# Gating weights of an attention and feed-forward kernel, loaded by blocks of columns

## What was changed

The columns of the gating weights are cut into eight blocks of 256, each with both matrices and all rows, so that block k holds what pieces 2k and 2k+1 of the products read. The host lays the weights out in this order ahead of the launch, so that each block is 128 rows of 2048 consecutive values. The on-chip tile takes the same order, each block has a semaphore of its own, and every second piece of the first period waits for its block. The loads are issued in the steps 2 to 9 of the fill.

```diff
+    WB = 8
...
-        wg8 = sb("wg8", [P, 2, KC, HID], FP8)
+        wg8 = sb("wg8", [P, WB, 2, KC, HID // WB], FP8)
...
-        wg_in, wl_in = sem("wg_in"), sem("wl_in")
+        wg_in = [sem(f"wg_in{i}") for i in range(WB)]
+        wl_in = sem("wl_in")
...
             def load_gating(k):
-                mat, c = k // KC, k % KC
-                pool.dma_start(wg8[:, mat, c, :], w_gating[mat, c * P:(c + 1) * P, :]).then_inc(wg_in, 16)
+                pool.dma_start(wg8[:, k].rearrange("p a c n -> p (a c n)"), w_gating[k]).then_inc(wg_in[k], 16)
...
             for j in range(STEPS):
-                if filled(j - 1):
-                    load_gating(j - 1)
+                if filled(j - 2):
+                    load_gating(j - 2)
...
                 if m == 0:
                     pe.wait_ge(xqT_done, R * (q + 1))
-                    if q == 0:
-                        pe.wait_ge(wg_in, 16 * 2 * KC)
+                if q == 0 and m % 2 == 0:
+                    pe.wait_ge(wg_in[m // 2], 16)
...
-                    mm = nc.tensor.matmul(g_bank[m % 2][:], wg8[:, 0, c, m * P:(m + 1) * P], xqT[q % 2][:, c, :],
+                    mm = nc.tensor.matmul(g_bank[m % 2][:], wg8[:, m // 2, 0, c, m % 2 * P:(m % 2 + 1) * P], xqT[q % 2][:, c, :],
...
-                    mm = nc.tensor.matmul(f_bank[m % 2][:], wg8[:, 1, c, m * P:(m + 1) * P], xqT[q % 2][:, c, :],
+                    mm = nc.tensor.matmul(f_bank[m % 2][:], wg8[:, m // 2, 1, c, m % 2 * P:(m % 2 + 1) * P], xqT[q % 2][:, c, :],
...
+        if name == "L0_ffn_w_gating":
+            n, d, h = a.shape
+            a = np.ascontiguousarray(a.reshape(n, d // 128, 128, 8, h // 8).transpose(3, 2, 0, 1, 4)).reshape(8, 128, -1)
```

## What the kernel has to compute

```python
def ffn(x, w_gating, w_linear):              # w_gating [2, 512, 2048], w_linear [2048, 512]
    gate_value = gelu(qdot(x, w_gating[0]))  # qdot: both operands in float8_e4m3, result bf16
    ff1 = qdot(x, w_gating[1])
    return qdot(gate_value * ff1, w_linear)
x = x + xattn(layernorm(x), ctx, ctx, Wc, bc)  # 16 heads in 4 groups, then @ Wc.T + bc
x = x + ffn(layernorm(x), w_gating, w_linear)
```

## The kernel as it stood

| | |
|---|---|
| median of three runs | 1249.65 us |
| profiled execution, own time | 1250.79 us |
| its span | 1249.0 us |
| granted TensorE clock, mean | 0.992 |
| TensorE busy (matmuls) | 1200.5 us, 96% |
| VectorE, ScalarE, GpSimd busy | 817.7, 627.7, 285.9 us |
| chain that ended last | 93% TensorE, 3% VectorE, 1% DMA |

### One profiled run, no edit

The page is one execution under the profiler, slowest core; times in us unless marked ns, Lnnn a source line. Parts: engine busy times, 40 slices in busy tenths (PEclk is TensorE's granted clock), DMA queues, the critical chain, the costliest instruction groups (busy, mean ns, idle before and its releaser), DMA issues.

```text
span 1249.0 us, 19034 instructions
## 1 busy us (share of the span) xinstructions
PE 1200.5 (96%) x6147; PEld 625.6 (50%) x6224; DVE 817.7 (65%) x1422; ACT 627.7 (50%) x1122; POOL 285.9 (23%) x405
## 2 busy tenths in 40 slices
PE   4788999999999999999999999999999999999998
PEld 2444546455454545546455454645545455454543
DVE  5686666766766666666666766676666667665532
ACT  2455454554646455554555545455454554545332
POOL 3244212122212222222222221212222122321100
PEclk9798999999999999999999999999999999999999
DMA  7888525343352534425243351534425253351000
GB/s 214 195 201 116 154 65 155 103 134 112 109 160 64 161 85 125 139 77 163 75 144 118 98 157 61 161 94 138 116 95 168 68 155 92 104 148 38 1 34 34
DMA packets 91329, 144.66 MB, mean 116 GB/s; under 512 B 12768, under 2 KB 24032, under 8 KB 91232
## 3 DMA queue, kind: packets, MB, share of 16 engines
q1 hardware_dynamic: 87968, 140.30, 37.5%
q0 software_dynamic: 3264, 3.15, 3.1%
HBM read 85.20 MB, written 50.33 MB: 109 GB/s over the span
## 4 chain that ended last, share of the span: by engine, by line
PE 93%; DVE 3%; DMA 1%; issue 1%; SPq 1%; ACT 0%; POOL 0%; DVEq 0%; POOLq 0%
PE bank L709 18%; PE bank L693 18%; PE bank L685 18%; PE bank L651 14%; PE bank L614 5%; PE bank L628 5%; PE bank L593 5%; PE bank L632 4%; PE bank L542 2%; PE bank L557 2%; PE bank L667 1%; DVE negmax L853 1%; PE bank L601 1%; DMA hi_scratch<-xT_hi 1%; DMA qT<-negmaxT 1%
## 5 line engine op out<-in xcount | busy, mean ns | idle before, releaser
L447 ACT ACTIVATE gate<-bank 128x512 bf16<-128x512 f32 x256 | 152.3, 595 | 292.4 <-PE bank L685 291.1
L853 DVE TENSOR_REDUCE negmax<-bank 128x4 f32<-128x512 f32 x256 | 174.2, 690 | 170.3 <-PE bank L593 169.8
L693 PE MATMUL bank<-xqT,wg 128*128 128x512 bf16 x1009 | 261.8, 379 | 0.8
L685 PE MATMUL bank<-xqT,wg 128*128 128x512 bf16 x962 | 250.5, 380 | 3.7
L709 PE MATMUL bank<-wl,act_raw 128*128 128x512 fp8e4 x1024 | 250.3, 381 | 0.0
L903 DVE TENSOR_TENSOR act_raw<-bank,gate 128x512 fp8e4<-128x512 f32 x256 | 174.6, 683 | 46.9 <-PE bank L693 41.2
L413 ACT ACTIVATE probs<-bank 128x512 f32<-128x512 f32 x256 | 138.7, 591 | 115.1 <-PE bank L614 115.0
L693 PEld LDWEIGHTS bank<-xqT,wg 128*128 128x128 fp8e4 x1024 | 100.1, 98 | 120.9 <-ACT probs L413 0.3
L314 POOL TENSOR_TENSOR attn_lo<-attn,attn_hi 128x512 fp32r<-128x512 f32 x64 | 84.2, 1315 | 303.8 <-ACT attn_hi L427 303.8
L593 PE MATMUL bank<-kbd,xT_hi 128*128 128x512 f32 x256 | 137.6, 537 | 15.0 <-DVE negmax L853 8.7
L709 PEld LDWEIGHTS bank<-wl,act_raw 128*128 128x128 fp8e4 x1024 | 88.0, 98 | 117.2 <-issue 31.8
(11 more groups left out here) (60 smaller groups left out, 1432.3 us busy)
## 6 DMA issues: line engine op xcount, KB each, us to landing
qT<-hi_scratch SPq DMA_DIRECT2D x128, 256.0 KB, 3.7
x_t<-in_x SPq DMA_DIRECT2D x64, 256.0 KB, 2.8
hi_scratch<-xT_hi SPq DMA_DIRECT2D x64, 256.0 KB, 2.0
lo_scratch<-xT_lo SPq DMA_DIRECT2D x64, 256.0 KB, 2.2
kbd<-kT SPq DMA_DIRECT2D x256, 64.0 KB, 2.4
qT<-lo_scratch SPq DMA_DIRECT2D x64, 256.0 KB, 3.3
out<-out_t SPq DMA_DIRECT2D x64, 256.0 KB, 2.1
ctx_t<-in_ctx SPq DMA_DIRECT2D x16, 256.0 KB, 3.1
```

Of the source, the lines that this page charges most:

```text
L447: nc.scalar.activation(gate[t % 2][:], g_bank[t % 2][:], ACT.Gelu_apprx_tanh).then_inc(gelu_done, 1)
L685: mm = nc.tensor.matmul(g_bank[m % 2][:], wg8[:, 0, c, m * P:(m + 1) * P], xqT[q % 2][:, c, :], start=(c == 0), stop=(c == KC - 1))
L693: mm = nc.tensor.matmul(f_bank[m % 2][:], wg8[:, 1, c, m * P:(m + 1) * P], xqT[q % 2][:, c, :], start=(c == 0), stop=(c == KC - 1))
L853: nc.vector.tensor_reduce(negmax[s % 2][:].rearrange("p (j g) -> p g j", j=J)[:, g, :], b[:].rearrange("p (j t) -> p j t", j=J), AX.X, ALU ...
```

## A guess before measuring

The prediction took TensorE as the bound (93% of the chain, busy 96% of the span), with only the fill's end able to move. 1249.65 minus 2 gave about 1247.8 us, 8 times in 10 between 1245 and 1251.

## Timing with the edit

New time over old: 0.9983, so close to no change.

The kernel with the change takes 1248.95 us (median of 12 runs, 1243.41 to 1252.49) against 1249.95 us for the kernel before, run beside it. The ratio on record is 0.9983, with a 95% interval of 0.9975 to 0.9992: about 2.1 us less, between 1.0 and 3.1; the two medians alone differ by 1.0. Single runs of either kernel lie further apart than that, so the ratio says that there is a gain, and the traces say where it is.

What follows compares the result with a forecast made beforehand.

Steps and rivals of the forecast that it cites:

- Only the end of the fill can move: Whole kernel: later periods are unchanged TensorE work, so time moves only by what the fill's end, before 107.3 us, moves.
- Of the 4.63 us that TensorE waited for the maxima, 1 to 3 go; 2 were taken: Early fill: maxima queue behind one load's packets, not two; 1 to 3 of 4.63 us go, 2 taken.
- The price of a load, 3.2 us of all sixteen engines: DMA engines: one gating load costs about 3.2 us of all sixteen, from 3.1% of 1249 us over twelve loads.
- The remaining load goes out 0.8 us earlier: Early fill: the load issued at 27.10 us goes about 0.8 us earlier, as the issue ahead (0.79) falls away.
- The waits on single blocks bring nothing by themselves: Fill's end: no gain alone; they keep a fill ending 2 us sooner from meeting the old wait for all eight.
- The other side: Last fill step: late load crowds first-period query and key transfers, costing 3.2 us with nothing gained earlier; 1252.8 us.

## Review

### Why the prediction was right

The change makes the kernel about 2 us faster (ratio 0.9983, interval 0.9975 to 0.9992). Forecast were 2 us less, 1247.8 us, from a shorter wait early in the fill; the median was 1248.95. The main cause is the gating load that no longer goes out in step 1. It stood in the DMA engines together with the next one while TensorE waited for the row maxima of the first sequence, without which the first scores can't run. Shown: with the first load alone moved elsewhere, and the old layout and the old single wait kept, the kernel's ratio to the one before is 0.9985 (0.9976 to 0.9994), the same gain; with the blocks and their semaphores alone and the loads left in their old steps it is 0.9997 (0.9989 to 1.0006), none. And it goes by dose: with two gating loads around it the small transfer of the maxima took 8.27 and 7.39 us, with one 6.27 to 6.84, with none 4.60 (one execution of each kernel). With all loads one step later still, so that none is around it, the kernel took 1245.90 us, ratio 0.9961.

Point by point:

- *Only the end of the fill can move.* Right: the first gating product starts 1.65 us earlier, at 105.70 in place of 107.35 us, and the span is 1.6 us shorter. From its first to its last start the stage of gating products takes 46.0 us before and 45.9 after.
- *Of the 4.63 us that TensorE waited for the maxima, 1 to 3 go; 2 were taken.* Right by size: 1.49 us went (3.14 left). The start of the scores moved by 1.10, since the transfer was issued 0.54 us later in this execution; the rest of the 1.65 came later in the fill, 0.34 of it in the pace of eight matmuls that took between 1.06 and 1.91 us across the kernels. The 2 was taken from the middle of the range and not worked out, so that the ratio's 2.1 lies so near to it is in part luck.
- *The price of a load, 3.2 us of all sixteen engines.* About right: after the change 142 packets of the one load left in the stretch from 26 to 34.5 us took 3.0 us. Not all of a load's time was in the way: the gating queue's packets in that stretch took 4.8 us before, 1.7 us more, and the transfer of the maxima 1.63 us more.
- *The remaining load goes out 0.8 us earlier.* Off: it went from 27.10 to 26.79, 0.3 us earlier, since a wait of GpSimd ahead of it ended 0.43 us later in this execution (23.22 against 22.79 us). Nothing hung on it.
- *The waits on single blocks bring nothing by themselves.* Right, by the kernel with the blocks alone. The reason given for having them, that a fill which ends 2 us sooner would meet the old wait for all eight loads, doesn't hold: the last load goes out earlier along with the fill. With the first load moved to step 5 the last one was issued at 96.2 us in place of 97.1, the first product started at 105.8 us, and the trace shows no wait for the loads there. What needs the blocks is the last load, which the change puts one step later, at 103.4 us. With that order and the single wait for all eight, TensorE stood idle for 7.50 us, the first product started at 114.03, the granted clock fell to 0.50, and the kernel took 1259.77 us, 0.7% more than before.
- *The other side: the late load crowds the transfers of the first period.* No sign of it. The kernel with the change, which has the late load, and the one with only the first load moved, which hasn't, start their first product at 105.7 and 105.8 us, and from its first to its last start the stage takes 45.9 us in both.

The Trainium skill, page "DMA: Bandwidth & Descriptors", section "Issuing engines are not separate DMA queues", says that DMAs interleave on the same 16 DMA engines whichever engine started them. The trace agrees: from 26 to 34.5 us GpSimd's and SyncE's queues share the engines by 56.3 and 41.7% before, 35.8 and 60.3% after, and SyncE's has 99.2% where no gating load is in it. The page's section "Queues, rings and completion order" adds that an engine takes turns between its queues packet by packet; no run here shows the turns, nor that the packets counted in the profile are the ones meant. If they are, packets of 0.31 us on one queue against 0.10 on the other would make such turns dear for the short ones.

What stays open: how much of the 2.1 us of the ratio is the transfer's. The traces have one execution of each kernel, and in those the points of the fill scatter by up to about 1 us between kernels with the same number of loads. And a part may come by the clock. With two loads around the maxima the mean granted clock was 0.992 or less in 13 of 23 runs of the kernel before and in 6 of 12 with the blocks alone; with one load it was so in 2 of 12 runs with the change and in 1 of 12 with the first load moved (with the late loads and the single wait, where the clock falls at the seam as well, in all 6). Runs at 0.992 or less were longer than those at 0.995 or more, by 0.5 us in the kernel before (medians 1250.76 against 1250.25) and by 1.4 us with the blocks alone (1250.86 against 1249.48). No run separates a shorter wait from the clock that may come with it.

### What to carry to other kernels

Weight loads that are needed late can cost time early if they share the DMA engines with a small transfer that everything waits for; look for it in the chain of waits as a small DMA with a long time (here 8 KB in 8.27 us), and issue them after it has landed. A split into blocks with a semaphore each brought nothing by itself here; it paid by letting the loads start later without making the first consumer wait for the last one.

### What the runs showed of the hardware

- A packet of the gating loads, which turn float32 into 8-bit floats on the way, took 0.31 us of a DMA engine before (76.6 us for 244 packets) and 0.34 after (48.7 us for 142). A packet of SyncE's queue took 0.10 us in both, and 0.10 with that queue alone (99.2% of 8.5 us on 16 engines for 1316 packets).
- An idle stretch of 7.50 us on TensorE, with the granted clock at 0.50, was followed by three groups of matmuls that took 4.94 us in place of 2.90. In that run 7.50 us idle and 2.0 us of slower matmuls belong together, so each idle microsecond cost about 1.3.
- The granted clock isn't the whole of TensorE's pace in the fill: from 40 to 44 us it was 1.00 in the changed kernel and with the first load moved, yet the same eight matmuls took 1.06 and 1.40 us.
- The same 8 KB transfer of maxima landed in 1.8 us (median of 48) after the fill and in 8.27 us beside two gating loads.
